# A sparse message-passing layer: virtual rows with packed overflow in place of per-segment lists

## The diff under test

A list becomes a "virtual row": tile 0's rows are grouped by number, and a group of 8 to 31 rows is folded over the 128 partitions in 16 to 4 column blocks of uneven width; tile 1 becomes two lists of 64 rows in 2 blocks; tiles 2 to 10 stay whole rows and are scanned first. That makes 17 lists. Each gathers only 4 slots (3 in tile 0). Virtual rows with more entries are ranked, copied by a selection matmul (`pick`, `pack_rows`) into one of 3 packs of up to 128, and the pack's slots up to the 7th are gathered for them alone. A row is dense if a virtual row has an 8th entry or finds no place in a pack. Gathers: 44 + 18 for the lists, 10 for the packs, 72 in all, and one of `x` for the dense rows.

Dense rows are still done two a turn, but SyncE loads each row of `adj` broadcast to all 128 partitions from DRAM, and one VectorE instruction over 1354 columns multiplies and sums it. ScalarE, not VectorE, builds the weight matrices (`Copy` with a scale). The diagonal is loaded with a strided DMA. `x`'s part of the update is computed early for all tiles; tile 0's sums have a PSUM bank of their own. Update and norms are done for tiles 1 to 10 together, then for tile 0.

```diff
-    CUTS = [(0, 128, 448, 832, NC), (0, 384, NC)] + [(0, NC)] * (TILES - 2)
-    SLOTS_OF_TILE = [SLOTS - 1] * (TILES - 2) + [5, 5]
-    GROUPS = [(0, 4), (4, 7), (7, 9), (9, 10), (10, 11)]
-    NORMS = [(0, 4), (4, 7), (7, 9), (9, 11)]
+    # (first row, rows, slots, ((blocks, width), ...))
+    LISTS = [(t * P, P, 4, ((1, NC),)) for t in list(range(4, TILES)) + [2, 3]] + [
+        (128, 64, 4, ((1, 340), (1, N - 340))),
+        (192, 64, 4, ((1, 368), (1, N - 368))),
+        (0, 8, 3, ((2, 18), (4, 52), (10, 111))),
+        (8, 16, 3, ((2, 41), (3, 130), (3, 294))),
+        (24, 21, 3, ((2, 55), (2, 259), (2, 363))),
+        (45, 21, 3, ((2, 91), (4, 293))),
+        (66, 31, 3, ((1, 151), (3, 401))),
+        (97, 31, 3, ((2, 226), (2, 451))),
+    ]
+    PACKS = [(0, REST, 4 * P, NP), (REST, HALF, P, 4 * P), (HALF, V, 0, P)]
+    PIECES = ([("list", v) for v in range(WIDE)] + [("pack", 0)] + [("list", v) for v in range(WIDE, HALF)]
+              + [("pack", 1)] + [("list", v) for v in range(HALF, V - 1)] + [("pack", 2), ("list", V - 1)])
+    COUNT = [K[n] if kind == "list" else LAST - PK[n] for kind, n in PIECES]
+    GROUPS = [(4, 8), (8, 11), (1, 4), (0, 1)]
+    NORMS = [(1, TILES, 3), (0, 1, 5)]
...
 SyncE, dense rows:
+                with sp.Fori(0, pairs) as q:
+                    sp.wait_ge(ix_two_ready, c * (PAIRS + 1) + q + 1)
+                    sp.sem_inc(passed, 1)
+                    for e in range(2):
+                        row = sp.value_load(ix_two[0:1, e:e + 1], min_val=0, max_val=N - 1)
+                        sp.dma_start(arow[e], adj[bass.ds(row, 1), :].rearrange("a n -> (a n)").partition_broadcast(P)
+                                     ).then_inc(arow_in, 16)
...
 VectorE, dense rows:
                     with v.Fori(0, pairs) as q:
+                        v.wait_ge(arow_in, c * (PAIRS * 32) + q * 32 + 32)
                         for e in range(2):
                             r = q * 2 + e
                             v.wait_ge(msg_ready, c * CHUNK + r + 1)
-                            for k, (lo, hi) in enumerate(THIRDS):
-                                v.wait_ge(row_ps[k], c * CHUNK + r + 1)
-                                v.scalar_tensor_tensor(msg[:, e, lo:hi], msg[:, e, lo:hi], 1.0, work(k)[:, 0:hi - lo],
-                                                       ALU.mult, ALU.mult,
-                                                       accum_out=sum3[:, k, bass.ds(r, 1)]).then_inc(third_used[k], 1)
+                            v.scalar_tensor_tensor(msg[:, e, :], msg[:, e, :], 1.0, arow[e], ALU.mult, ALU.mult,
+                                                   accum_out=aggh[:, bass.ds(r, 1)]).then_inc(row_used, 1)
+                        v.wait_ge(row_used, c * CHUNK + q * 2 + 4)
+                        v.tensor_copy(ix_two[:, :], ix_all[:, bass.ds(q * 2 + 2, 2)]).then_inc(ix_two_ready, 1)
...
 ScalarE, weights:
+                    for k in range(COUNT[p]):
+                        ins = nc.scalar.activation(w_of(p, k), unit, ACT.Copy, scale=w8[:, lo + k:lo + k + 1])
...
 VectorE, a pack's rows; TensorE copies them:
+                for n in range(a, b):
+                    v.tensor_scalar(pick[:, n - a, :], q1, rank[:, n:n + 1], packed[:, n:n + 1],
+                                    ALU.is_equal, ALU.mult).then_inc(pick_ready, 1)
+                for n in range(a, b):
+                    ins = pe.matmul(work(0)[:, 0:PAY], pick[:, n - a, :], pay[:, n, :], start=(n == a), stop=(n == b - 1))
...
 VectorE, order of the end:
+            self_sums()
+            adds(10, 12)
             heavy_rows()
+            pack_columns(2)
+            pack_nodes(2)
+            adds(12, 13)
+            input_bias()
+            adds(13, 15)
+            centre(0)
+            centre(1)
+            centre(2)
+            scaled(0)
+            adds(15, 16)
+            norms(0)
+            adds(16, 18)
+            normed(0)
+            adds(18, len(PIECES))
+            centre(3)
+            scaled(1)
+            norms(1)
+            normed(1)
```

More of the change, by code:

```diff
@@ new lines, in layer @@
+    R = [rows for _, rows, _, _ in LISTS]
+    K = [k for _, _, k, _ in LISTS]
+    M = [sum(m for m, _ in spans) for spans in SPANS]
+    assert all(sum(m * w for m, w in spans) == N for spans in SPANS[WIDE:])
+    TILE = [r0 // P for r0 in R0]
+    WIDTH = [max(w for _, w in spans) for spans in SPANS]
+    WIDTH_AT = [sum(WIDTH[HALF:v]) for v in range(V + 1)]
+    WIDTH1 = max(WIDTH[WIDE:HALF])
+    SIZES = sorted(set(R[WIDE:]))
+    SIZE_AT = {r: sum(SIZES[:SIZES.index(r)]) for r in SIZES}
+    PARTS_OF = {R[v]: M[v] for v in range(WIDE, V)}
@@ new lines, in layer @@
+    BEFORE_DENSE = WIDE + 4
+    BEFORE_TABLE = 3
+    COUNT = [K[n] if kind == "list" else LAST - PK[n] for kind, n in PIECES]
+    FIRST_SLOT = [sum(COUNT[:p]) for p in range(len(PIECES) + 1)]
+    LANDED = [16 * sum(COUNT[p % STREAMS:p + 1:STREAMS]) for p in range(len(PIECES))]
+    W_AT = [sum(K[u] * R[u] for u in range(WIDE, v)) for v in range(V + 1)]
+    SROW, WCOL, JCOL, IDCOL, PAY = 0, D, D + SLOTS, D + 2 * SLOTS, D + 2 * SLOTS + 1
+    RANK, ROWS, BACK = 64, 96, 100
+    S_BANKS = [(0, 4, 0), (4, REST, 0), (REST, WIDE, 2), (WIDE, WIDE + 4, 0), (WIDE + 4, V, 0)]
@@ new lines, in layer @@
+        flat = adj_sb[:, :, :].rearrange("p t n -> p (t n)")
+        at = sum(K[:WIDE]) * P
+        at2 = at + (LAST - PK[0]) * (NP - 4 * P)
+        w_pack0 = flat[:, at:at2]
+        arow = [flat[:, at2:at2 + N], adj1[:, :, :].rearrange("p v n -> p (v n)")[:, 0:N]]
+        msg = flat[:, at2 + N:at2 + 3 * N].rearrange("p (e n) -> p e n", n=N)
+        assert at2 + 3 * N <= WIDE * NC and N <= (HALF - WIDE) * WIDTH1
+        assert REST * K[0] * P <= REST * NC and at2 <= REST * NC
+        diag_v = sb("diag_v", [P, TILES], F32)
@@ L182, in new_bank, with agg, adj_of, w_of @@
         def new_bank(k):
-            return work((k + 3) % 4)
+            bank, at0 = NEW_AT[k]
+            return work(bank)[:, at0:at0 + (GROUPS[k][1] - GROUPS[k][0]) * P]
+        def agg(lo, hi):
+            return work(0)[:, lo:hi] if hi <= P else aggp[:, lo:hi]
+        def adj_of(v):
+            if v < WIDE:
+                return adj_sb[:, v, :]
+            if v < HALF:
+                return adj1[:, v - WIDE, 0:WIDTH[v]]
+            return adj0[:, WIDTH_AT[v]:WIDTH_AT[v + 1]]
+        def w_of(p, k):
+            kind, n = PIECES[p]
+            if kind == "list" and n >= WIDE:
+                return w_split[:, W_AT[n] + k * R[n]:W_AT[n] + (k + 1) * R[n]]
+            if kind == "list":
+                return flat[:, (n * K[0] + k) * P:(n * K[0] + k + 1) * P]
+            lo, hi = PACKS[n][2], PACKS[n][3]
+            first = sum((LAST - PK[c]) * (PACKS[c][3] - PACKS[c][2]) for c in range(1, n))
+            return (w_pack if n > 0 else w_pack0)[:, first + k * (hi - lo):first + (k + 1) * (hi - lo)]
         table = nc.dram_tensor("d_table", (NP, D), F32, kind="Internal").ap()
@@ L266, in _ @@
             sp.dma_start(xt[0:TAIL, FULL, :], x[FULL * P:N, :]).then_inc(xtail_in, 16)
[L267 to L290, removed]
+            sp.wait_ge(x_in[BANKS - 1], 16)
+            for v in range(WIDE):
+                if v == BEFORE_TABLE:
+                    for k in range(BANKS):
+                        a, b = k * TPB, min((k + 1) * TPB, TILES)
+                        sp.wait_ge(d_ready, k + 1)
+                        sp.dma_start(table[a * P:b * P, :].rearrange("(t p) d -> p t d", p=P),
+                                     d_rows[:, a:b, :]).then_inc(table_out, 16)
+                rows = min(P, N - R0[v])
@@ L291, in _, with load_split @@
                 if rows < P:
                     sp.wait_ge(adj_pad, 2)
-                sp.dma_start(adj_sb[0:rows, t, 0:N], adj[t * P:t * P + rows, :]).then_inc(adj_in[u], 16)
+                sp.dma_start(adj_sb[0:rows, v, 0:N], adj[R0[v]:R0[v] + rows, :]).then_inc(adj_in[v], 16)
+            def load_split(v):
+                col = 0
+                for first, m, w in STEPS[v]:
+                    sp.dma_start(adj_of(v)[first * R[v]:(first + m) * R[v], 0:w],
+                                 adj[R0[v]:R0[v] + R[v], col:col + m * w].rearrange("r (b w) -> b r w", w=w)
+                                 ).then_inc(adj_in[v], 16)
+                    col += m * w
@@ new lines, in _ @@
+            sp.wait_ge(adj1_pad, 2)
+            for v in range(WIDE, HALF):
+                load_split(v)
+            sp.wait_ge(adj0_pad, 1)
+            for v in range(HALF, V):
+                load_split(v)
+            every = adj.rearrange("a b -> (a b)")
+            sp.wait_ge(diag_pad, 1)
+            sp.dma_start(diag_v[:, 0:FULL], every[0:FULL * P * (N + 1):N + 1].rearrange("(t p) -> p t", p=P),
+                         allow_slow_non_contiguous=True).then_inc(diag_in, 16)
+            sp.dma_start(diag_v[0:TAIL, FULL:TILES], every[FULL * P * (N + 1)::N + 1].rearrange("(t p) -> p t", p=TAIL),
```

(338 more changed lines are left out.)

837 lines of the change are left out of this document (425 added, 412 removed).

## The computation

```python
# x: (1354, 128) f32, adj: (1354, 1354) f32, not negative, mostly zero, diagonal always set
# how adj is drawn: w = (1 + arange(1354)) ** -0.5 ; w = w / w.mean()
#   p_ij = 0.0014771 * w_i * w_j ; an entry is set if it or its mirror is drawn
def layer(x, adj, msg_w, msg_b, upd_w, upd_b, ln_w, ln_b):
    s = x @ msg_w[:, :D].T
    d = x @ msg_w[:, D:].T
    messages = gelu(s[:, None, :] + d[None, :, :] + msg_b)       # exact gelu
    aggregated = einsum('ijd,ij->id', messages, adj)
    new = concatenate([x, aggregated], -1) @ upd_w.T + upd_b
    h = gelu(new) + x
    return layernorm(h) * ln_w + ln_b
out = layernorm(x + layer(x, adj, ...))
```

## The kernel as it stood

| | us |
|---|---|
| median of 3 runs | 185.66 |
| the profiled execution | 183.78 (span 182.0) |
| VectorE busy | 151.2 (83%) |
| GpSimd busy | 114.2 (63%) |
| TensorE busy | 104.8 (58%) |
| ScalarE busy | 85.3 (47%) |
| `max`, 15 scans | 17.8 |
| `max_index`, 15 scans | 17.8 |
| dense rows: their gelu (L400) | 22 of them, 31.2 |

### Profiler output for the unedited kernel

The page is one execution under the profiler, slowest core; times in us unless marked ns, Lnnn a source line. Parts: engine busy times, 40 slices in busy tenths (PEclk is TensorE's granted clock), DMA queues, the critical chain, the costliest instruction groups (busy, mean ns, idle before and its releaser), DMA issues.

```text
span 182.0 us, 1970 instructions
## 1 busy us (share of the span) xinstructions
PE 104.8 (58%) x442; PEld 67.2 (37%) x442; DVE 151.2 (83%) x394; ACT 85.3 (47%) x99; POOL 114.2 (63%) x109
## 2 busy tenths in 40 slices
PE   0899035000004699789899897479664992807420
PEld 0793013000004699411111111179664771705410
DVE  6599999999989999799999999799384866674642
ACT  2268443344300182778878876044415423526340
POOL 3005777777774887777777777787778778720000
PEclk9999755555555559955555555556998598555555
DMA  5979998322111501121211221210121131220000
GB/s 140 312 231 359 375 376 324 102 80 58 57 44 43 172 29 43 31 59 47 54 58 43 58 58 43 61 29 29 43 58 32 43 101 33 53 74 0 29 0 23
DMA packets 9902, 17.31 MB, mean 95 GB/s; under 512 B 2039, under 2 KB 6796, under 8 KB 9894
## 3 DMA queue, kind: packets, MB, share of 16 engines
q1 hardware_dynamic: 6154, 9.67, 15.1%
q0 software_dynamic: 3376, 7.32, 13.9%
q10 hardware_dynamic: 364, 0.23, 0.6%
HBM read 15.80 MB, written 1.41 MB: 95 GB/s over the span
## 4 chain that ended last, share of the span: by engine, by line
DVE 27%; ACT 16%; issue 7%; PE 5%; DVEq 1%; ACTq 0%
ACT msg L400 8%; DVE adj_sb L713 6%; DVE msg L685 6%; DVE g L723 6%; PE aggp L933 3%; ACT g L378 3%; DVE stats L738 2%; DVE y L758 1%; DVE y L772 1%; DVE y L766 1%; ACT sd L423 1%; PE work_ps L942 1%; DVE mv L740 1%; DVE d_rows L754 1%; ACT d_rows L416 1%
## 5 line engine op out<-in xcount | busy, mean ns | idle before, releaser
L325 POOL DMA_INDIRECT g<-d_table,top_j x101 | 111.3, 1102 | 43.3 <-issue 29.9
L933 PE MATMUL aggp<-adj_sb,g 128*128 128x128 f32 x202 | 33.9, 343 | 18.3 <-ACT g L378 18.3
L933 PEld LDWEIGHTS aggp<-adj_sb,g 128*128 128x128 f32 x202 | 32.2, 253 | 20.2 <-ACT g L378 20.2
L685 DVE SCALAR_TENSOR_TENSOR msg<-msg,work_ps 128x452 f32<-128x452 f32 (+1 forms) x66 | 36.9, 622 | 2.4 <-PE work_ps L906 1.2
L906 PE MATMUL work_ps<-part,sel 128*128 128x452 bf16 (+1 forms) x66 | 33.0, 539 | 5.3 <-DVE msg L685 3.9
L400 ACT ACTIVATE msg<-dT,sTh 128x1354 f32<-128x1354 f32 x22 | 31.2, 1424 | 7.4 <-DVE msg L685 7.3
L378 ACT ACTIVATE g<-g 128x896 f32<-128x896 f32 (+3 forms) x17 | 14.1, 836 | 29.7 <-DVE g L723 29.6
L359 ACT ACTIVATE msg<-adj_sb 128x1354 f32<-128x1354 f32 x11 | 14.6, 1330 | 18.2 <-DVE adj_sb L529 18.2
L906 PEld LDWEIGHTS work_ps<-part,sel 128*128 x66 | 6.8, 104 | 31.3 <-DVE msg L685 16.8
L535 DVE MAX8 top_w<-adj_sb 128x8 f32<-128x1356 f32 (+5 forms) x15 | 17.8, 1194 | 0.4
L543 DVE FIND_INDEX8 top_j<-top_w,adj_sb 128x8 uint32<-128x1356 f32 (+5 forms) x15 | 17.8, 1189 | 0.0
(11 more groups left out here) (126 smaller groups left out, 138.0 us busy)
## 6 DMA issues: line engine op xcount, KB each, us to landing
adj_sb<-in_adj_dram SPq DMA_DIRECT2D x10, 677.0 KB, 6.3
g<-d_table,top_j POOLq DMA_INDIRECT x101, 2.7
xt<-in_x_dram SPq DMA_DIRECT2D x2, 256.0 KB, 4.4
d_table<-d_rows SPq DMA_DIRECT2D x2, 256.0 KB, 2.4
adj_sb<-in_adj_dram SPq DMA_DIRECT2D x1, 391.4 KB
out_dram<-y SPq DMA_DIRECT2D x1, 256.0 KB
d_table<-d_rows SPq DMA_DIRECT2D x1, 192.0 KB, 2.7
out_dram<-y SPq DMA_DIRECT2D x1, 192.0 KB
```

What stands on the lines that cost most here:

```text
L325: pool.indirect_dma_start(g[:, FIRST_SLOT[seg] + k, :], None, table, bass.IndirectOffsetOnAxis(top_j[:, n:n + 1], 0)).then_inc(g_in[u], 16)
L685: v.scalar_tensor_tensor(msg[:, e, lo:hi], msg[:, e, lo:hi], 1.0, work(k)[:, 0:hi - lo], ALU.mult, ALU.mult, accum_out=sum3[:, k, bass.ds( ...
L933: ins = pe.matmul(aggp[:, t * P:(t + 1) * P], g[:, n, :], diag[:, n, :], start=False, stop=(k == hi - 1), skip_group_check=True)
```

## Forecast, written ahead of the run

Two chains were taken to bound the kernel, VectorE's dense rows and GpSimd's gathers. Dense rows ending at 121 us, plus 22 of norms and adds, plus 12 of tile 0's end, made 155; predicted 154 us, range 140 to 170.

## Timing with the edit

Change in run time: -22.6%.

The changed kernel takes 144.40 us (median of 4 runs, 142.28 to 144.78) beside 184.99 us for the kernel before in the same comparison (4 runs, 184.32 to 185.74). The ratio is 0.7745, 95% interval 0.7629 to 0.7861: faster by about 22%. It goes by fast runs alone, for the changed kernel those of 142.28 and 144.30 us, and so lies a little under 144.40 / 184.99 = 0.78. The forecast was 154 us in a range of 140 to 170.

A forecast was written before the change was run, and what follows sets the result against it.

The forecast's parts named there:

- both bound together: Whole kernel before: VectorE, 83% busy with dense rows after all scans, and GpSimd's 101 gathers, 111.3 us, run side by side.
- How many rows stay dense: Dense rows on VectorE: nearly only rows of tiles 2 and up stay dense, 6 to 8 of the 22.
- the end of the dense rows: VectorE: three to four turns, the first one's load hidden, take 24 to 34 us, to about 121.
- the overflow of the packs: Packs overflow, 12 or more rows stay dense, six turns of 10 us: 190 us; chance of slower by over 1%: 0.03.
- The price of a turn: Dense loop: about 7 us of load plus 3 us of multiplies, 10 us a turn against 3.49.
- When the dense rows begin: VectorE: dense rows begin near 92 us instead of 75, since adds and packs come ahead of them.
- What stands behind the dense rows: After the dense rows: norms of ten tiles and 22 slots' adds, about 22 us, then tile 0's end, 12.
- tile 0's end: Last part of the kernel, after the norms of ten tiles: 12 us in the sum.
- the 13 us it was likened to: End of the kernel before, from 168.70 us on, taken as the likeness for tile 0's own end.
- The last gathers: GpSimd, behind the dense rows: the last 7 gathers are covered by about 22 us of norms and adds.
- The price of a gather: GpSimd: gathers of 1.10 us each, so 29 fewer take away 32 us.
- The diagonals' move to ScalarE: Weight matrices: 15.5 us of VectorE work goes to ScalarE.

## Review

### Why the range held and the sum was off

**The main cause.** Two chains of nearly equal length bounded the kernel before, the dense rows on VectorE and the gathers on GpSimd, and the change shortened both: the dense rows from 22 (11 turns) to 2 (one turn), and the gathers from 101 to 72. The kernel before, cut to one dense turn (which leaves out 20 of the 22 rows), took 178.2 us; cut to 72 gathers, 174.9; with both cuts 148.1, against 185.6 whole. The changed kernel takes 144.4. That both bound together was forecast, and holds. With 29 gathers added whose data nobody reads, 101 in all again, the changed kernel takes 165.1 us, so the gather count still is on the path.

**How many rows stay dense: wrong, 2 and not 6 to 8.** Two dense rows make a turn. The forecast had three to four turns and the end of the dense rows near 121 us; one turn ran and they ended at 98.1. The forecast argued from row 0's many neighbours that tile 0's rows would leave, and guessed the remainder too high. Counted in `adj`, 18 of the 22 dense rows lie in tile 0 (rows 0 to 58) and all of these have room in 16 to 6 blocks; two more (1268 and 1308) were dense because the last tiles had 5 slots and now have 7; 453 and 456 stay. The packs take 94, 117 and 122 virtual rows of 128, so the overflow of the packs, the forecast's way to a slower kernel, did not occur.

**The price of a turn: nearly right.** 10 us were expected for the load and multiplies of two rows. With 11 turns forced on the changed kernel it took 260.6 us, 11.6 a turn against 3.49 before; the load alone is 5.95 us from the second issue to landing, and the 0.8 us from the indices to the first issue and the 1.1 us more to the second were not in the sum. With 22 dense rows this change would have been a loss of some 75 us.

**When the dense rows begin: right within 3 us.** Forecast near 92 us, first multiply at 95.1. Ranks, picks, packs and early adds do come ahead of them.

**What stands behind the dense rows: too low, 44.4 us and not 34.** The norms of ten tiles with the adds took 19.8 us (110.84 to 130.6; forecast 22), tile 0's end 11.9 (130.6 to 142.5; forecast 12, though the 13 us it was likened to are 13.3 in the trace). The term that was missing is 12.7 us between 98.1 and 110.84, in which VectorE mostly waits: TensorE was still at the sums of earlier lists and a pack (12 matmuls to 98.4), then at the diagonal terms, the dense rows' term and 22 more matmuls to 108.35. The forecast looked at VectorE alone there. This miss of 10 us hid part of the 23 us by which the end of the dense rows was put too late (121 and not 98.1), so the total is off by 12.5 us (155 and a span of 142.5). That the time lies within the range owes something to luck: two larger misses went opposite ways.

**The last gathers: right.** They were to be covered by the norms. The last starts at 115.9 and VectorE adds the last ones from 130.66 on. But gathers in the middle are not covered: of the 29 that were added, 20 stood in front of the dense rows' own gather (of `x`), and the kernel took 20.7 us more.

**The price of a gather: too low, but not a term of the sum.** The forecast took 29 gathers as 32 us of GpSimd, 1.10 us each, which is busy time alone. The last gather starts 43.3 us earlier. From one start to the next are 1.25 us, 36 us for 29; most of the rest is that the 101 gathers before took 16 us more than 101 times their median of 0.944 us, and the 72 of the changed kernel only 6.4 more. What goes with the stretched ones is in the last section.

**The diagonals' move to ScalarE** took 15.5 us from VectorE. What it is worth by itself was not run. The kernel before with both cuts and its diagonals still on VectorE is only 3.7 us slower than the changed one, but leaves out work, so the worth of the move, the cost of the packs and the effect of the order are not separated.

### What to carry to other kernels

When two engines' chains end at about the same time, shortening one buys little (4% and 5.5% here) and both together buy far more (20%). Before a change, count each chain by itself, with its pitch and not its busy time, and judge the change by the longer of what is left. A slow path taken rarely can be allowed to get slower (3.3 times here), as long as the data that sends work there is counted and not guessed; and in an in-order queue the small request in the middle, which the rest waits for, makes all that is put in front of it cost time.

### What the runs showed of the hardware

A gather of one row per partition cost GpSimd the same for rows of 64 and of 512 bytes. In the run of the changed kernel with 29 gathers added, these moved 64 bytes a row beside the others' 512:

```profile
L462 POOL DMA_INDIRECT g<-d_table,top_j x62: 940/944/2099, 16.6 to 145.9; - x62
...
L466 POOL DMA_INDIRECT spare<-d_table,top_j x25: 940/945/1416, 21.8 to 148.6; - x25
```

The median is 0.94 us, and 0.30 of issue stand before the next. The busy time is not the time to the data: in the kernel before a gather landed 2.4 to 2.6 us after issue between 25 and 60 us. The Trainium skill, in "Perfetto Trace Analysis", section "DMA Instruction — SWDGE (GPSIMD)", says that the profiler's end for such a DMA is when the descriptors are generated and not when the data has moved; this trace agrees. It also fits that the bytes of a row do not show in it.

A gather can take longer when VectorE works beside it. In the changed kernel one kept GpSimd over four times as long as the median. Two broadcast rows of `adj` were being loaded then, but VectorE was also at work without a gap, from 86.22 to 90.50, and the gather ended at 90.63:

```profile
86.53 4.10 POOL L458 DMA_INDIRECT g<-d_table,top_j  x1 [0.30 <-issue]
...
86.68 1.08 DVE L823 TENSOR_TENSOR y<-d_rows,pay 128x896 f32<-128x896 f32 x1
...
87.17 0.34 SPq L401 DMA_DIRECT2D adj<-in_adj_dram  x1
...
89.56 0.94 DVE L900 TENSOR_SCALAR adj<-iota,row_id 32x1408 f32<-32x1408 f32 x1
```

The run with 29 gathers added tells the two apart. There the same two loads were issued at 83.06 and 84.21 and landed 5.5 to 7.0 us after their issue, while VectorE waited 6.30 us, until 89.65. The gathers under them took 0.94 to 0.95 us:

```profile
84.21 0.34 SPq L405 DMA_DIRECT2D adj<-in_adj_dram  x1
84.81 0.94 POOL L466 DMA_INDIRECT spare<-d_table,pack_j  x1 [0.30 <-issue]
86.06 0.95 POOL L462 DMA_INDIRECT g<-d_table,top_j  x1 [0.30 <-issue]
87.31 0.94 POOL L462 DMA_INDIRECT g<-d_table,top_j  x1 [0.30 <-issue]
88.56 0.94 POOL L462 DMA_INDIRECT g<-d_table,top_j  x1 [0.30 <-issue]
89.65 0.56 DVE L871 TENSOR_TENSOR g<-g,pack 128x384 f32<-128x384 f32 x1 [6.30 <-DMA g<-d_table,pack_j]
```

And the longest gather of the kernel before, 2.95 us, has no load of `adj` beside it, but a row of VectorE's diagonals and adds, and it ends at 138.58, 0.82 us after the last of them:

```profile
135.63 2.95 POOL L325 DMA_INDIRECT g<-d_table,top_j  x1 [0.30 <-issue]
135.67 1.08 DVE L713 TENSOR_TENSOR adj_sb<-ident,top_w 128x896 f32<-128x896 f32 x1
136.67 1.09 DVE L723 TENSOR_TENSOR g<-g,s_rows 128x896 f32<-128x896 f32 x1
```

So the loads alone do not stretch a gather, and long instructions of VectorE that follow each other without a gap go with the stretched ones. Not every instruction of VectorE does it: a gather at 85.27 in the changed kernel, under six short ones (84.66 to 86.29), took 0.95 us. No run takes away VectorE's work at one of the long gathers and nothing else, so the cause is read from these traces and not tested. It also means that the two chains of this kernel are not wholly separate: where VectorE has less to do, the gathers end earlier. With one dense turn in place of 11 in the kernel before, its 101 gathers kept GpSimd 108.6 us in place of 111.3.
